# Layer normalisation: the variance's constant carried as a third record of the statistics

**Profiler page.** The page is one execution under the profiler, slowest core; times in us unless marked ns, Lnnn a source line. Parts: engine busy times, 40 slices in busy tenths (PEclk is TensorE's granted clock), DMA queues, the critical chain, the costliest instruction groups (busy, mean ns, idle before and its releaser), DMA issues.

```text
span 647.5 us, 9307 instructions
## 1 busy us (share of the span) xinstructions
PE 583.9 (90%) x3248; PEld 404.0 (62%) x3248; DVE 414.7 (64%) x1024; ACT 319.0 (49%) x506; POOL 116.4 (18%) x94
## 2 busy tenths in 40 slices
PE   9677899999978989889898989888899997999997
PEld 4466677888853746555554646455567886465597
DVE  4799536567588485667757585766755567644354
ACT  4074234344435565656657565755654343444352
POOL 1320240333000111013110311101112272100000
PEclk9888999999999999999999999999999999999999
DMA  4124704810004010010101010010000000000001
GB/s 109 51 58 99 210 3 113 171 28 1 1 22 142 0 51 1 5 47 1 49 0 49 0 49 0 17 32 0 1 2 0 1 1 0 0 1 1 1 2 32
DMA packets 43897, 21.85 MB, mean 34 GB/s; under 512 B 14656, under 2 KB 40971, under 8 KB 43862
## 3 DMA queue, kind: packets, MB, share of 16 engines
q1 hardware_dynamic: 43862, 21.40, 12.5%
HBM read 20.79 MB, written 0.52 MB: 33 GB/s over the span
## 4 chain that ended last, share of the span: by engine, by line
PE 67%; DVE 21%; ACT 5%; issue 4%; POOL 2%; DVEq 0%; ACTq 0%; POOLq 0%
PE ps L1606 9%; PE ps L1624 9%; PE ps L1700 8%; PE ps L1706 6%; PE ps L1830 5%; PE ps L1848 4%; PE ps L1661 3%; PE ps L1678 3%; PE ps L1356 2%; PE ps L1854 2%; DVE stat L882 2%; PE ps L1686 2%; DVE yt L876 2%; POOL rstd L522 2%; ACT cf L608 2%
## 5 line engine op out<-in xcount | busy, mean ns | idle before, releaser
L703 ACT ACTIVATE zr<-ps 128x512 fp32r<-128x512 f32 x96 | 57.4, 598 | 81.2 <-PE ps L1606 77.6
L522 POOL TENSOR_TENSOR rstd<-rv,minus_half 128x4 f32<-128x4 f32 x34 | 47.3, 1391 | 272.9 <-DVE rv L891 272.9
L1133 DVE SCALAR_TENSOR_TENSOR zr<-ps,zr 128x512 fp32r<-128x512 f32 x96 | 64.6, 690 | 49.3 <-ACT zr L703 48.9
L1706 PEld LDWEIGHTS ps<-wl,z 128*128 128x128 f32 x512 | 64.0, 192 | 17.5 <-ACT z L773 8.7
L1700 PE MATMUL ps<-cf,wl 128*128 128x512 f32 x128 | 65.3, 612 | 7.0 <-ACT cf L608 7.0
L1706 PE MATMUL ps<-wl,z 128*128 128x128 f32 x512 | 68.4, 276 | 0.0
L876 DVE TENSOR_TENSOR yt<-ps,z 128x512 f32<-128x512 f32 x32 | 22.1, 692 | 67.8 <-ACT z L778 40.2
L1327 DVE SCALAR_TENSOR_TENSOR z<-z,kc 128x512 f32<-128x512 f32 x48 | 34.5, 751 | 39.0 <-ACT z L832 37.3
L832 ACT ACTIVATE z<-ps,cols 128x512 f32<-128x512 f32 x48 | 32.9, 688 | 48.1 <-PE ps L1830 48.0
L1356 PE MATMUL ps<-filler 128*128 128x512 bf16 x217 | 54.5, 391 | 0.9 <-POOL filler L511 0.9
L773 ACT ACTIVATE z<-ps,vl 128x512 f32<-128x512 f32 x64 | 43.1, 687 | 24.1 <-PE ps L1700 23.9
(11 more groups left out here) (258 smaller groups left out, 1099.3 us busy)
## 6 DMA issues: line engine op xcount, KB each, us to landing
wl<-in_L_attn_W SPq DMA_DIRECT2D x16, 256.0 KB
big<-in_L_cond_weight SPq DMA_DIRECT2D x32, 64.0 KB, 1.7
arena<-in_L_cond_expert_wi SPq DMA_DIRECT2D x1, 1024.0 KB, 6.6
arena<-in_L_cond_expert_wo SPq DMA_DIRECT2D x4, 256.0 KB, 7.5
big<-in_L_ffn_q_w SPq DMA_DIRECT2D x2, 512.0 KB, 5.2
big<-in_L_ffn_k_w SPq DMA_DIRECT2D x2, 512.0 KB, 7.3
tree_v<-in_L_ffn_v_w SPq DMA_DIRECT2D x2, 512.0 KB, 6.9
arena<-in_L_cond_share_wi SPq DMA_DIRECT2D x1, 768.0 KB, 6.9
```

What stands on the lines that cost most here:

```text
L522: nc.gpsimd.tensor_tensor(rstd[:, half, :], rv[:, half, :], minus_half[:, :], ALU.pow).then_inc(S_["rstd"], 1)
L703: nc.scalar.activation(hidden_part(h, n, 0), ps[h][:, n % 2, :], ACT.Relu).then_inc(S_[k + "_hi"], 1)
L1133: V.scalar_tensor_tensor(hidden_part(h, n, 1), ps[h][:, n % 2, :], 0.0, hidden_part(h, n, 0), ALU.max, ALU.subtract).then_inc(S_[k + "_lo" ...
L1706: ins = T.matmul(ps[h][:, 2, tok(h, i)], z(h, c)[:, tok(h, i)], wl[s][:, 4 * D + FF + c * D:4 * D + FF + (c + 1) * D], start=False, stop=( ...
```

**Starting point.**

| | before |
|---|---|
| time, median of 3 (lowest to highest) | 652.55 us (649.43 to 652.72) |
| profiled execution, span | 647.5 us |
| TensorE matmul busy | 583.9 us, 90% |
| VectorE busy | 414.7 us, 64%, 1024 instructions |
| ScalarE busy | 319.0 us, 49% |
| GpSimd busy | 116.4 us, 18%, 94 instructions |
| the power on GpSimd (L522), 34 times | 47.3 us, 1391 ns each |
| centred rows times the power (L902), 68 times | 26.2 us, 426 ns each |
| chain that ended last, by engine | PE 67%, DVE 21%, ACT 5%, issue 4%, POOL 2% |

**Reference program.**

```python
def _ln(x, scale, bias):
    m = jnp.mean(x, axis=-1, keepdims=True)
    v = jnp.var(x, axis=-1, keepdims=True)
    return (x - m) * jax.lax.rsqrt(v + EPS_LN) * scale + bias

for i in range(NUM_BLOCKS):          # 8
    residual = x
    Q = fmap(x @ Wq[i] + bq[i]); K = fmap(x @ Wk[i] + bk[i])
    value = x @ Wv[i] + bv[i]
    KV = jnp.einsum('nsh,nsh->nh', K, value); Ksum = jnp.sum(K, axis=1)
    V = Q * KV[:, None, :] * (1.0 / (Q * Ksum[:, None, :] + EPS_ATTN))
    x = _ln(gelu(V @ Wo[i] + bo[i]) + residual, ln1_s[i], ln1_b[i])
    residual = x
    x = _ln(gelu(gelu(x @ W1[i] + b1[i]) @ W2[i] + b2[i]) + residual, ln2_s[i], ln2_b[i])
```

**Change tried.** The statistics of a tile become three records of three numbers each instead of two: `bn_stats` writes the first two, and the third is set once to count 0, mean 0 and a sum of squares of `EPS * D`, with the adapter's constant at the start and the layers' constant ahead of the layers. `bn_aggr` reads all nine numbers, so that the variance it gives holds the constant. The addition to the four variances is gone; the last `bn_aggr` raises `var`, GpSimd reads the variances in place (every second number of `mv`), and the centring waits for `var` where it had followed the addition.

```diff
@@ -235,10 +235,9 @@
         xt = [sb(f"xt{n}", [P, 2, TILES, D]) for n in range(2)]
         cf = sb("cf", [P, 2, HT])
         yt = sb("yt", [P, 2, TILES, D])
-        stat = sb("stat", [P, 2, TILES, 6])
+        stat = sb("stat", [P, 2, TILES, 9])
         after_stats = sb("after_stats", [P, 1])
         mv = sb("mv", [P, 2, TILES, 2])
-        rv = sb("rv", [P, 2, TILES])
         rstd = sb("rstd", [P, 2, TILES])
         small = sb("small", [P, 2, 64])
         small2 = sb("small2", [P, 2, 64])
@@ -479,7 +478,7 @@
 
             load(gate1b[:, :, :], I["L1_cond2_g1"].rearrange("(c p) n -> p c n", p=P), "ld_g")
             load(gate2b[:, :], I["L1_cond2_g2"], "ld_g")
-            sp.wait_ge(S_["dve"], 2)
+            sp.wait_ge(S_["dve"], 4)
             load(kc[:, K_GOAL:K_END], konst[:, K_GOAL:K_END], "ld_n")
             for t, q in enumerate("qkv"):
                 load(node_rows[t * LEAVES:t * LEAVES + NODES, :], I[f"L1_ffn_{q}_node_w"], "ld_n")
@@ -519,7 +518,7 @@
             def root(n, half):
 
                 pool.wait_ge(S_["var"], n)
-                nc.gpsimd.tensor_tensor(rstd[:, half, :], rv[:, half, :], minus_half[:, :], ALU.pow
+                nc.gpsimd.tensor_tensor(rstd[:, half, :], mv[:, half, :, 1], minus_half[:, :], ALU.pow
                                         ).then_inc(S_["rstd"], 1)
 
             pool.wait_ge(S_["ld_b"], 16 * 5)
@@ -853,6 +852,8 @@
 
             dve.wait_ge(S_["ld_ids"], 48)
             dve.wait_ge(S_["ld_const"], 16)
+            own.step(V.memset(stat[:, :, :, 6:8], 0.0))
+            own.step(V.memset(stat[:, :, :, 8:9], EPS_COND * D))
             own.step(V.memset(node_rows[:, :], 0.0))
             own.step(V.memset(node_bias[:, :], 0.0))
             own.link(V.tensor_copy(idf[:, :, :], ids[:, :, :]))
@@ -879,19 +880,22 @@
 
                 own.sync()
                 for i in range(TILES):
-                    own.step(V.bn_stats(stat[:, h, i, :], yt[:, h, i, :]))
-
-            def moments(h, eps, seen):
+                    own.step(V.bn_stats(stat[:, h, i, 0:6], yt[:, h, i, :]))
+
+            def moments(h, seen):
 
                 own.after(seen)
                 own.step(V.memset(after_stats[:, :], 0.0))
                 for i in range(TILES):
-                    own.step(V.bn_aggr(mv[:, h, i, :], stat[:, h, i, :]))
+                    ins = V.bn_aggr(mv[:, h, i, :], stat[:, h, i, :])
+                    if i < TILES - 1:
+                        own.step(ins)
+                ins.then_inc(S_["var"], 1)
                 own.sync()
-                V.tensor_scalar(rv[:, h, :], mv[:, h, :, 1], eps, None, ALU.add).then_inc(S_["var"], 1)
-
-            def centre(h):
-
+
+            def centre(h, n):
+
+                dve.wait_ge(S_["var"], n)
                 return own.mark(V.tensor_tensor(yt[:, h], yt[:, h], spread(mv[:, h, :, 0], D), ALU.subtract))
 
             def normalise(n, h, centred):
@@ -929,8 +933,8 @@
                 dve.wait_ge(S_["a_out"], h + 1)
                 add_residual(h, ps[h][:, 3, :], xt[0][:, h].rearrange("p i d -> p (i d)"))
                 stats(h)
-                moments(h, EPS_COND, own.n)
-                centred = centre(h)
+                moments(h, own.n)
+                centred = centre(h, h + 1)
                 if h == 1:
                     dve.wait_ge(S_["p_mmc"], PREP["bat"])
                     condition(0)
@@ -1165,6 +1169,9 @@
             def col(r, s):
                 return vl[s][:, r:r + 1]
 
+            def centred_rows(l, h, n):
+                return centre(h, norm_count(l, h, n) + 2)
+
             def keys(l, h):
 
                 dve.wait_ge(S_["f_ke"], l * 2 + (h + 1))
@@ -1227,8 +1234,8 @@
 
             def layer(l, s, first=False, final=False):
                 if not first:
-                    moments(1, EPS_LN, own.n)
-                    centred = centre(1)
+                    moments(1, own.n)
+                    centred = centred_rows(l - 1, 1, 1)
                 k_done = keys(l, 0)
                 less = queries_less(l, 0)
                 summed = key_sums(0, k_done)
@@ -1237,25 +1244,26 @@
                 if not first:
                     scale(l - 1, 1, 1, centred)
                 sums(l, 0, 0)
-                moments(0, EPS_LN, own.n)
-                centred = centre(0)
+                moments(0, own.n)
+                centred = centred_rows(l, 0, 0)
                 q_done = queries(1, s, queries_less(l, 1))
                 scale(l, 0, 0, centred)
                 denominator(1, key_sums(1, keys(l, 1)), q_done)
                 weighted_values(l, 1, s)
                 sums(l, 1, 0)
-                moments(1, EPS_LN, own.n)
-                scale(l, 1, 0, centre(1))
+                moments(1, own.n)
+                scale(l, 1, 0, centred_rows(l, 1, 0))
                 sums(l, 0, 1)
-                moments(0, EPS_LN, own.n)
-                scale(l, 0, 1, centre(0))
+                moments(0, own.n)
+                scale(l, 0, 1, centred_rows(l, 0, 1))
                 if not final:
                     sums(l, 1, 1)
 
+            own.link(V.memset(stat[:, :, :, 8:9], EPS_LN * D))
             per = -own.n
             layer(0, 0, first=True)
             lead = own.n
-            per += lead + TILES + 2
+            per += lead + TILES + 1
             with dve.Fori(0, LAYERS // 2 - 1) as it:
                 own.base, own.n = it * (2 * per) + lead, 0
                 layer(it * 2 + 1, 1)
@@ -1271,9 +1279,9 @@
 
             layers_out(0)
             sums(last, 1, 1)
-            moments(1, EPS_LN, own.n)
+            moments(1, own.n)
             x_rest("g", "g_xf", 2, 0)
-            scale(last, 1, 1, centre(1))
+            scale(last, 1, 1, centred_rows(last, 1, 1))
             first_tokens("g", 2, 0)
 
             def enter_goal(step):
```

**After the run.** Change in run time: -0.49%.

| | before | after |
|---|---|---|
| time, median of 13 (lowest to highest) | 651.24 us (649.43 to 655.05) | 647.13 us (646.06 to 649.69) |
| ratio after / before | | 0.9951, 95% interval 0.993 to 0.9972 |
| profiled execution: its time, span | -, 647.5 us | 648.9 us, 647.0 us |
| VectorE instructions, busy | 1024, 414.7 us | 993, 413.0 us |

By the ratio the changed kernel is 0.49% faster, 3.2 us of 651.24, where 2.3 us had been forecast; the two medians lie 4.1 us apart. The two profiled spans differ by 0.5 us only. That is no contradiction: an execution's span goes with the TensorE clock granted in it, given as the mean share of full speed (over the 13 executions of the changed kernel, 647.6 to 647.8 us at a mean clock of 0.986 and 644.0 to 644.1 us at 0.995), and two single executions need not match in that.

What follows compares the result with a forecast made beforehand. The prediction took the eight attention layers, about 36 us each, as bound by a chain of waits alternating between TensorE and the normalisation path. Its terms, 1.7 + 0.4 + 0.4 - 0.2 = 2.3 us gained, gave 650.2 us, range 648.2 to 652.4 us.

Steps and rivals of the forecast that it cites:

- The power starts about 0.07 us after the last aggregation: Normalisation after attention: without the add, GpSimd can start about 0.07 us after the last aggregation, gaining 0.21 us.
- the gain of that as 0.21 us in each of eight layers: Second half after attention: 0.18 + 0.03 = 0.21 us gained, passed on by TensorE; eight times, 1.7 us.
- VectorE's own step at a layer's start: Second half after the feed-forward, read at the next layer's start: 0.05 us gained after the new wait; eight times, 0.4 us.
- The longer aggregation: Each aggregation reads nine elements instead of six: 0.01 us lost per group of four, 0.2 us over the chain's normalisations.
- The rival in which the aggregation's time grows with its elements: Chain's aggregations: 0.2 us more per group, 3.2 us over sixteen, ending near 653.8 us; no chance of its own given.
- The sum for the layers: Eight attention layers: 1.7 us after attention plus 0.4 us at layer starts, less 0.2 us for longer aggregations.
- part of 0.4 us: The first stage's (adapter's) two normalisations and the ends together: may give another 0.4 us.

**Why the prediction was right in direction and wrong in one step and in size.**

The main cause of what the change gained in the layers is the order of two starts. Without the addition, GpSimd's power (the variances raised to -1/2) can start 0.02 to 0.03 us ahead of VectorE's centring, and where it does, as in the first and the last layer, it takes 1.01 us instead of 1.38. That shortened the stage of the layers from 267.43 to 266.05 us. Holding the power back by a 0.10 us operation, with the addition still gone, brought the stage to 267.23 us and the kernel to 651.28 us, ratio 1.0008 (0.9981 to 1.0035) to the kernel before, at a mean clock of 0.9855 that is itself lower. Holding the centring back by a 0.06 us operation instead brought 263.27 us and 644.56 us, ratio 0.993 (0.9898 to 0.9962). The stage ran at full granted clock each time, so the order is shown as the cause of its 1.38 us. Of the whole 3.2 us, about 1.2 went with a more fully granted TensorE clock, whose cause is open, and about 0.6 us is not placed.

- The power starts about 0.07 us after the last aggregation instead of after the addition: right, 0.07 us.
- The forecast took the gain of that as 0.21 us in each of eight layers, with the power keeping its length and TensorE passing the time on: this step failed. In the six layers of the loop the power starts 0.03 us after the centring and lasts 1.53 us; it ends 0.87 us after the centring's end, as before (0.86 us), and 0.05 us per layer were gained from aggregation to scaling. In the first and last layer it starts first, and the gain is 0.56 us each. The trace before held the sign: the power took 1.38 to 1.49 us in 33 of its 34 places and 1.01 us in the only one that started ahead of the centring.
- VectorE's own step at a layer's start was to gain 0.05 us: mis-sized, it was at most 0.03 us in the trace. The centring starts 0.46 to 0.50 us after the first aggregation instead of 0.48 to 0.49 us (300.36 to 300.83 against 300.44 to 300.92, or 264.38 to 264.84 against 264.40 to 264.88).
- The longer aggregation costs 0.01 us per group: small as forecast, three in 0.29 to 0.30 us instead of 0.29. (The 147 to 149 ns that the forecast gave for one of before are its shortest and its median; the longest was 179.)
- The rival in which the aggregation's time grows with its elements did not happen: one took a median of 152 ns for nine elements against 149 for six.
- The sum for the layers was 1.9 us (1.7 + 0.4 - 0.2), measured 1.38 us; that the total came near was luck, as two parts of it were wrong in opposite ways: six layers gained less than forecast and two more.
- The time fell out of the range at the low end for two further reasons. No term stood for TensorE's clock. Over 68 executions of the kernel before the mean granted clock was 0.9874, over 25 of the changed one 0.9908. At nearly equal clock the spans differ by about 2 us (645.9 against 644.0 us at 0.994 to 0.995), so by this estimate about 1.2 of the 3.2 us came with the clock. It came again when the changed kernel was run a second time, and the change in the layers alone had it (0.9899) while the change in the adapter alone had it hardly (0.9880). Why it is granted more fully was not found. And the forecast time was counted from 652.55 us, the median of three executions, where thirteen gave 651.24 us: 1.3 of the 3.1 us between 650.2 and 647.13 us lie in that starting point.
- The adapter was taken as part of 0.4 us. Its first normalisation did shorten by 0.55 us in the trace (2.09 to 1.54 us from the aggregation to the scaling), but with the change there alone the ratio was 1.0002 (0.998 to 1.0025), so nothing of it is shown at the end.

The Trainium skill, "SBUF — State Buffer", says in its section "Who interferes with whom" that a VectorE instruction with two SBUF inputs contends with a GpSimd instruction that reads SBUF. In the section "SBUF: two separate sides" it says that whichever of the two starts first has the port pair they share for its whole instruction, while the other fully blocks. For GpSimd as the second the traces agree: whether the power started 0.01 or 0.17 us after the centring, it ended 0.86 to 0.89 us after the centring's end (0.97 to 0.99 us at a layer's start). For VectorE as the second they don't: up to 0.03 us behind a power of 1.01 us the centring took 0.71 to 0.73 us instead of 0.69, and 0.05 us behind it again 0.69 us, and it ended before the power did. The measurement decides, and it is what makes the order lopsided: second place costs GpSimd 0.52 us in the loop and VectorE at most 0.04 us.

**What to carry to other kernels.**

When an operation between two engines is taken out, look at who then starts beside whom: if an instruction whose work the change leaves alone has two lengths in the trace, its length may depend on a neighbour, and the saved time can be given back (0.05 us was left in a looped layer) or exceeded (0.56 us in the first and the last) by a few hundredths of a microsecond of order. If GpSimd's short operation is on the path and VectorE reads two SBUF tensors at that moment, try letting GpSimd start first, if need be by a tiny VectorE operation ahead of the large one; here one of 0.06 us took 2.78 us off the stage of the layers. This was seen in this one kernel only. For differences under 1%, compare stages between fixed instructions and spans at equal granted clock rather than two single spans.

**What was not expected of the hardware.**

- A start 0.02 to 0.03 us earlier or later changed GpSimd's 128x4 power between 1.01 and 1.53 us.
- VectorE picked the centring up about 0.05 us after the last aggregation in the loop (322.23 to 322.28) and 0.11 us after it in the first layer (214.86 to 214.97), while GpSimd followed 0.08 us after it in both. This is what decided the order; its cause was not tried.
- The mean granted clock over an execution differed from 0.976 to 0.995 between executions, and the span by about 1.2 us for each 0.003 of it (a median of 647.65 us at 0.986 and 644.0 us at 0.995 for the changed kernel).
